# Query and key columns by channel then head, and six stacked transfers an image instead of twelve

**Profile.** The page is one execution under the profiler, slowest core; times in us unless marked ns, Lnnn a source line. Parts: engine busy times, 40 slices in busy tenths (PEclk is TensorE's granted clock), DMA queues, the critical chain, the costliest instruction groups (busy, mean ns, idle before and its releaser), DMA issues. The chain is left out here.

```text
span 5295.4 us, 99252 instructions
## 1 busy us (share of the span) xinstructions
PE 4012.9 (76%) x31045; PEld 2929.0 (55%) x31045; DVE 3493.1 (66%) x11084; ACT 2130.0 (40%) x5155; POOL 2355.0 (44%) x2960
## 2 busy tenths in 40 slices
PE   9578887888888813888856698869999999983560
PEld 9456665666666611444434598536666666653550
DVE  3676666667676654777737543768888888875332
ACT  1376767666767711555634455311111111100220
POOL 2233333333333311222205655726666666656547
PEclk9799999999999955888977899979999999995785
DMA  6332333233323203222234222220000000012332
GB/s 202 74 77 69 72 74 74 70 72 76 74 68 74 58 23 92 60 62 65 61 81 145 64 70 64 77 81 4 5 4 5 4 5 4 5 37 76 101 108 76
DMA packets 506462, 333.05 MB, mean 63 GB/s; under 512 B 263041, under 2 KB 465233, under 8 KB 503393
## 3 DMA queue, kind: packets, MB, share of 16 engines
q1 hardware_dynamic: 483489, 284.71, 20.8%
q0 software_dynamic: 20224, 41.00, 2.7%
q10 hardware_dynamic: 2240, 1.05, 0.1%
HBM read 208.37 MB, written 116.52 MB: 61 GB/s over the span
## 5 line engine op out<-in xcount | busy, mean ns | idle before, releaser
L1741 PE MATMUL dil_ps<-dil_AT,dil_spread 128*128 128x274 f32 (+9 forms) x2496 | 703.6, 393 | 47.0 <-DVE dil_AV L1904 43.7
L614 DVE TENSOR_REDUCE vit_Mx<-vit_ps 128x2 f32<-128x394 f32 x1024 | 564.8, 565 | 262.9 <-PE vit_ps L357 224.7
L1803 POOL TENSOR_TENSOR dil_AV<-dil_AV 128x548 f32<-128x548 f32 (+8 forms) x288 | 402.5, 1398 | 459.8 <-DVE dil_AV L1904 455.3
L538 POOL CAST vit_parts<-vit_qk 128x197 bf16<-128x197 f32 x256 | 82.0, 351 | 1159.3 <-ACTq L487 1120.6
L495 ACT ACTIVATE vit_PR<-vit_ps 128x394 f32<-128x394 f32 x1024 | 480.1, 497 | 284.4 <-PE vit_ps L370 246.2
L1741 PEld LDWEIGHTS dil_ps<-dil_AT,dil_spread 128*128 128x128 f32 x2496 | 425.0, 190 | 251.1 <-issue 133.6
L1904 DVE TENSOR_TENSOR dil_AV<-dil_ps,dil_vpad 128x274 f32<-128x274 f32 (+9 forms) x1248 | 473.7, 409 | 116.2 <-PE dil_ps L1741 102.5
L357 PE MATMUL vit_ps<-vit_KS,vit_QS 96*128 96x197 bf16 x2048 | 361.8, 261 | 130.9 <-DMA vit_KS<-vit_scr 80.5
L1872 DVE TENSOR_TENSOR dil_PR<-dil_q,dil_kpad 128x1096 f32<-128x1096 f32 (+5 forms) x416 | 458.4, 1121 | 3.5 <-ACT dil_kpad L1770 3.1
L370 PE MATMUL vit_ps<-vit_QS,vit_KS 99*128 99x197 bf16 x2048 | 346.6, 257 | 100.0 <-ACT vit_PR L495 80.3
L614 DVE TENSOR_REDUCE att_Mx<-att_ps 128x1 f32<-128x274 f32 x768 | 316.7, 439 | 150.1 <-PE att_ps L357 130.0
(11 more groups left out here) (324 smaller groups left out, 9283.4 us busy)
## 6 DMA issues: line engine op xcount, KB each, us to landing
vit_scr<-vit_parts SPq DMA_DIRECT2D x128, 295.5 KB, 2.5
vit_QS<-vit_scr SPq DMA_DIRECT2D x768, 49.2 KB, 2.3
vit_KS<-vit_scr SPq DMA_DIRECT2D x768, 49.2 KB, 2.4
emb_XI<-in_x SPq DMA_DIRECT2D x16, 1182.0 KB, 8.4
att_scr<-att_parts SPq DMA_DIRECT2D x32, 411.0 KB, 2.8
att_QS<-att_scr SPq DMA_DIRECT2D x192, 68.5 KB, 2.7
att_KS<-att_scr SPq DMA_DIRECT2D x192, 68.5 KB, 3.0
moe_xs<-moe_zs SPq DMA_DIRECT2D x152, 64.0 KB, 1.8
```

Source lines behind the costliest of these rows:

```text
L614: e.tensor_reduce(Mx[:, g, ts[0]:ts[-1] + 1, h], SB[b][:, 0:JW].rearrange("p (t k) -> p t k", k=T), AX.X, ALU.max).then_inc(sfree[b], 1)
L1741: e.matmul(BB[j % BBS][:, c:T], spread[:, FOUR * gr + slot, :], AT[:, g % 2, s, c:T], start=True, stop=True).then_inc(b_ready, 1)
L1803: e.tensor_tensor(pairs[:, :, 0, c:T], pairs[:, :, 0, c:T], pairs[:, :, 1, c:T], ALU.add)\
```

**Starting point.**

| | before |
|---|---|
| median of 3 runs | 5298.21 us |
| profiled execution, its own time | 5297.24 us |
| span in the profile | 5295.4 us |
| granted TensorE clock, mean | 0.878 of full speed |
| TensorE matmul busy | 4012.9 us (76%) |
| VectorE busy | 3493.1 us (66%) |
| GpSimd busy | 2355.0 us (44%) |
| ScalarE busy | 2130.0 us (40%) |
| packets of the main transfer queue | 483,489, 284.71 MB |
| all packets, and those under 512 bytes | 506,462, and 263,041 |

**Computes.**

```python
# image stage: 4 layers, 197 tokens an image (32 images)
y = layernorm(h, ln1_w[i], ln1_b[i])
qkv = (y @ qkv_w[i] + qkv_b[i]).reshape(B, NTOK, 3, HEADS, hd)
q, k, v = qkv.transpose(2, 0, 3, 1, 4)
attn = softmax(einsum('bhnd,bhmd->bhnm', q, k) * hd ** -0.5)
o = einsum('bhnm,bhmd->bhnd', attn, v).transpose(0, 2, 1, 3).reshape(B, NTOK, DIM)
h = h + (o @ proj_w[i] + proj_b[i])          # then layer norm, a two-layer MLP, and the next layer
# token stage: one layer, 197 + 77 = 274 tokens
qkv = einsum('bnd,ed->bne', z, w_qkv).reshape(bs, N, 3, H, Dh)
# the same attention, without bias on q, k, v, then a product with w_agg
```

**Patch.** On the host, the query and key columns of the projection, and their biases, are put in the order channel then head (channel 0 of the eight heads, then channel 1, and so on). The value columns keep their order. The scratch is laid out by operand, part, partition row and token, instead of partition row first. The spill stays one transfer per image, with a rearranged destination. Each stack transfer can now take several neighbouring parts at once, and reads eight neighbouring scratch rows for one partition of `QS` or `KS`; an image takes three transfers for each operand instead of six. The waits count 96 instead of 192.

```diff
-        scr = nc.dram_tensor(f"{tag}_scr", (G, P, 2, 3, T), BF16).ap()
+        scr = nc.dram_tensor(f"{tag}_scr", (G, 2, 3, P, T), BF16).ap()
...
                         if k > 0:
-                            e.wait_ge(stacked[g], 192 * k)
-                        e.dma_start(scr[g], parts[:, g, :, :, :]).then_inc(spilled[g], 16)
+                            e.wait_ge(stacked[g], 96 * k)
+                        e.dma_start(scr[g].rearrange("x p c t -> c x p t"), parts[:, g, :, :, :]).then_inc(spilled[g], 16)
...
                         for x, dst in ((0, QS), (1, KS)):
-                            for row, part in enumerate((0, 1, 2, x, x + 1, 2 * x)):
-                                e.dma_start(dst[row * HD:(row + 1) * HD, k % 2, g, :, :],
-                                            scr[g, :, x, part, :].rearrange("(h d) t -> d h t", d=HD))\
-                                    .then_inc(stacked[g], 16)
+                            for row, part, n in ((0, 0, 3), (3, x, 2), (5, 2 * x, 1)):
+                                e.dma_start(dst[row * HD:(row + n) * HD, k % 2, g, :, :],
+                                            scr[g, x, part:part + n, :, :]
+                                            .rearrange("p (d h) t -> (p d) h t", h=HEADS)).then_inc(stacked[g], 16)
...
-                            e.wait_ge(stacked[g], 192 * (k + 1))
+                            e.wait_ge(stacked[g], 96 * (k + 1))
...
+    turned = np.arange(P).reshape(HEADS, HD).T.reshape(-1)
+    qk_order = np.concatenate([turned, P + turned, np.arange(2 * P, 3 * P)])
...
-        "vit_qkv": a[t0 + "qkv_w"], "vit_proj": a[t0 + "proj_w"], "vit_fc1": a[t0 + "fc1_w"],
+        "vit_qkv": a[t0 + "qkv_w"][:, :, qk_order], "vit_proj": a[t0 + "proj_w"], "vit_fc1": a[t0 + "fc1_w"],
...
-        "att_qkv": a["L0_attn_w_qkv"].T[None], "att_proj": a["L0_attn_w_agg"].T[None],
+        "att_qkv": a["L0_attn_w_qkv"].T[:, qk_order][None], "att_proj": a["L0_attn_w_agg"].T[None],
```

More of the change, by code:

```diff
@@ L2296 @@
         "pos": a[t0 + "pos_embed"][0],
-        "vit_qkv": a[t0 + "qkv_w"], "vit_proj": a[t0 + "proj_w"], "vit_fc1": a[t0 + "fc1_w"],
+        "vit_qkv": a[t0 + "qkv_w"][:, :, qk_order], "vit_proj": a[t0 + "proj_w"], "vit_fc1": a[t0 + "fc1_w"],
         "vit_fc2": a[t0 + "fc2_w"],
-        "vit_cols": np.stack([np.stack([a[t0 + "qkv_b"][l, :P], a[t0 + "qkv_b"][l, P:2 * P], a[t0 + "ln1_w"][l],
+        "vit_cols": np.stack([np.stack([a[t0 + "qkv_b"][l, :P][turned], a[t0 + "qkv_b"][l, P:2 * P][turned], a[t0 + "ln1_w"][l],
                                         a[t0 + "ln1_b"][l], a[t0 + "ln2_w"][l], a[t0 + "ln2_b"][l],
```

**Effect.** Change in run time: -1.2%.

| | before | after |
|---|---|---|
| median of 4 runs each | 5300.68 us | 5234.99 us (5230.93 to 5242.28) |
| ratio after / before | | 0.988, 95% interval 0.9859 to 0.9901 |
| span in the profile | 5295.4 us | 5240.4 us |
| granted TensorE clock, mean | 0.878 | 0.879 |
| packets of the main transfer queue | 483,489, 284.71 MB | 355,489, 284.65 MB |

The change makes the kernel 65.7 us faster by the medians, and 55 us by the two profiled executions. The clock and the bytes are nearly the same. The rows that answer to the earlier trace rows end at 1850 us, because the image stage now ends about 50 us sooner.

A forecast was written before the change was run, and what follows sets the result against it. TensorE's order of work and its waits set the pace in the two attention phases, no engine being saturated. Removing 82 us of stack waits, 40% given back, leaves about 50: 5298 - 50 = 5248 us, range 5195 to 5305.

The forecast's parts named there:

- the scores' data: Attention phases: six fewer stack issues, less the spill's cost, bring the data for the score products 1.6 to 2.1 us earlier.
- Removed waits: TensorE's waits on stacked copies: 70 of 94.3 us go in the image phase, 12 in the token phase, 82 in all.
- the long waits where a stage starts: Image phase: long TensorE waits on stacks at a phase start, not covered by the gain; longest 11.5 us.
- the share given back: Attention phases: 40% of the 82 us turns into TensorE waits for ScalarE's exponentials and VectorE's maxima, leaving about 50 us.
- The spill was expected to pay: Transfer queue: spill in 768 pieces of 394 bytes instead of 128 rows of 2,364, costing 0.5 to 1 us.
- the 2.6 us that would have cancelled the change: Rival: scattered spill holds the queue or lands over 2.6 us later, ending near 5345 us; chance of slower 0.10.
- Whole rows: Stack copies: rows of 3,152 bytes move instead of 394-byte pieces; no separate gain was given.
- the saved issues: Transfer queue, per image: six stack issues of 0.43 us instead of twelve, so 2.6 us instead of 5.2 to the last.

**Why the prediction was right.**

The main cause is the number of stack transfers that SyncE issues for an image between its spill and the first score product. Twelve issues took about 5.6 us, and six take 2.7 us. TensorE's wait for the stacked queries and keys in the image stage fell from 94.3 us in 59 waits to 18.2 us in 6. With twelve issues put back and everything else of the change kept, the kernel took 5303.8 us against 5235.0 for the change, and that wait was 99.3 us again.

- The forecast was 5248 us, in a range of 5195 to 5305; 5235.0 us was measured. The mechanism was right: the scores' data were to come 1.6 to 2.1 us earlier. After the spill's issue, the last stack's issue ended 2.2 us earlier (medians of 9.90 and 7.67 us), and a stack landed up to 0.3 us later.
- Removed waits: the prediction counted 70 us in the image stage and 12 us in the token stage. Measured were 76.1 and 4.6 us (23.8 to 19.2), so 80.7 us where 82 had been summed. That the sum agrees so closely is luck: two misses cancel. The token stage was overrated, since the two waits that stay there make up 19.2 us. The image stage was underrated; the prediction left out the long waits where a stage starts, and there the first addition after an MLP came 7.3 us earlier.
- The step that was mis-sized is the share given back. The prediction took 40%, 33 us, for new waits on ScalarE's exponentials and VectorE's maxima. In the image stage they grew by 13.5 and 6.6 us, 20.1 us or 25% of the removed waits. That leaves 80.7 - 20.1 = 60.6 us. The two profiled executions, from which these waits come, differ by 55 us, and the medians by 65.7 us.
- The spill was expected to pay 0.5 to 1 us and paid 1.3 (landing in 3.8 us where it was 2.5). It stayed under the 2.6 us that would have cancelled the change. Twelve stacks behind the scattered spill ended 8 us slower than the kernel before, although whole rows landed sooner (2.0 us against 2.4).
- Whole rows were not counted as a gain by themselves, and they are none: with twelve whole-row stacks nothing was gained. But they keep six stacks cheap. With the scratch rows padded apart, a stack issue took 0.61 us instead of 0.42 and landed 1.0 us later, and the kernel took 5273.1 us. The Trainium skill, Perfetto Trace Analysis, section DMA Instruction — HWDGE (DVE, Sync), says that the profiled length of such an instruction does not contain the data movement. The trace agrees: 49 and 148 KB were both issued in about 0.42 us and landed 2.4 to 2.7 us later.
- The prediction counted the saved issues once, for the image that they belong to. They also free the queue for the next spill. Before the change the queue came late to GpSimd's finished parts in 99 of the 128 images, after it in 68; on average the spill was issued 2.1 us after its parts before, and 0.6 us after. Six tiny copies behind the stacks, which delay no stack of their own image, cost 22.9 us; the same number of 49 KB copies there cost 62.6 us, and ahead of the stacks 291.5 us. For such copies, then, holding back the stacks of the same image costs more than holding the queue behind them. How the 65.7 us divide between the two was not measured: the copies took 0.59 to 0.60 us an issue, not the 0.43 of the saved stacks. Nor does the average lateness settle it: the last stack landed 15.1 us after its parts in the kernel before and 15.3 us after them with the tiny copies, which is yet 37 us faster.
- New order and layout are not needed for the gain. With the old ones, and only half of the rows stacked from the third round on, the running part of the image stage took 1535.1 us against 1534.6 with the change and 1577.3 before. That kernel also moved half of the stacked bytes, with old values left in the other rows, so it does not show what six old transfers with all the bytes would do.

**What to carry to other kernels.**

Count what one issuing queue does in order for each step of the loop (issues, blocking waits, landings), and lay it beside the step's compute: here each of the 128 passes of an image through the image stage saved six issues of 0.43 us (and each of 32 in the token stage), and the kernel became 1.2% faster with nearly the same bytes and clock. A host-side order of columns that makes neighbouring rows contiguous can turn many transfers into few; check the issue time and landing of the new form, since a spill that scatters pays for a read that gathers. To tell late data from a busy queue, put the same extra transfers once ahead of and once behind the suspected ones.

**What the runs showed of the hardware.**

- The issue time on the SyncE queue depended on the form of the access, not on its bytes: 0.42 us for 49, 98 and 148 KB of contiguous source rows, 0.61 us for the same stacks from padded rows, and 0.59 us for copies of only 512 bytes within HBM, from the scratch to a spare buffer.
- Landing hardly shrank with size below 49 KB. In the image stage the 512-byte copies landed in 2.0 us, the 49 KB stacks in 2.0 to 2.5. The Trainium skill, DMA: Bandwidth & Descriptors, section Anatomy of one DMA — SWDGE (gpsimd) path, gives a fixed part of about 2.0 us for a transfer that GpSimd issues. These were issued by SyncE, for which that section gives no figure; the 2.0 us of the smallest is the same number.
- Writing 394-byte pieces to HBM made the 295 KB spill land 1.3 us later (2.5 to 3.8), while reading whole rows in place of 394-byte pieces, in transfers of 49 KB, brought 0.4 us (2.4 to 2.0).
